# Cross-attention in a decoder layer: split keys and queries turned through DRAM to pairs of heads, and the row maxima spread over the sequence

**Profile.** One profiled execution on the slowest core, in us unless ns is written; L12 is line 12 of the kernel. 1 busy time (PEld: TensorE's weight loads), 2 busy tenths in 40 slices (PEclk: granted clock), 3 DMA queues, 4 the chain that ended last, 5 costly groups with the idle time before them and its releaser, 6 DMA issues. The chain is left out here.

```text
span 1415.5 us, 28664 instructions
## 1 busy us (share of the span) xinstructions
PE 1260.8 (89%) x9931; PEld 998.8 (71%) x9931; DVE 1007.8 (71%) x3422; ACT 586.9 (41%) x1106; POOL 642.0 (45%) x510
## 2 busy tenths in 40 slices
PE   5999999999869999999999999999999945899993
PEld 2566666666547777787877878878778734799992
DVE  6879888987646878878788787887878742344441
ACT  2323333333223554545545455554555422244441
POOL 1335454545444435434564645646365541344442
PEclk9999999999988999999999999999999977999997
DMA  4999900000000120212212221122212248744444
GB/s 131 214 208 214 211 0 1 0 1 1 1 26 22 59 71 16 73 63 69 73 38 82 75 72 61 51 82 71 76 33 68 74 157 302 207 79 78 81 65 116
DMA packets 83107, 117.53 MB, mean 83 GB/s; under 512 B 9097, under 2 KB 70486, under 8 KB 82902
## 3 DMA queue, kind: packets, MB, share of 16 engines
q1 hardware_dynamic: 62454, 94.06, 23.6%
q0 software_dynamic: 12304, 14.10, 6.0%
q10 hardware_dynamic: 8208, 7.53, 1.9%
HBM read 81.53 MB, written 64.09 MB: 103 GB/s over the span
## 5 line engine op out<-in xcount | busy, mean ns | idle before, releaser
L1312 DVE CUSTOM_DVE_ANT_0 scored<-psum_c,bias_row 100x362 f32<-100x362 f32 x512 | 261.5, 530 | 76.1 <-issue 71.6
L1142 ACT ACTIVATE probs<-psum_c 121x800 f32<-121x800 f32 (+1 forms) x192 | 161.1, 839 | 83.4 <-PE psum_c L982 82.0
L956 PE MATMUL psum_c<-keys,qb_hi 128*100 128x362 f32 x512 | 175.0, 368 | 12.4 <-DVE row_max L1312 9.6
L1976 POOL DMA_INDIRECT acc_scratch<-y,x x57 | 88.0, 1543 | 142.3 <-DMA acc_scratch<-y,x 111.5
L1230 POOL TENSOR_TENSOR rstd_c<-var_eps_c,neg_half_c 100x1 f32<-100x1 f32 x32 | 17.9, 559 | 280.6 <-DVE var_eps_c L1272 280.6
L979 PE MATMUL psum_c<-shift,shift_w 116*121 116x400 f32 (+1 forms) x384 | 141.4, 368 | 0.7 <-DVE shift L1321 0.7
L286 PE MATMUL psum_m<-u_t,w_in 128*128 128x400 f32 x320 | 130.3, 540 | 6.9 <-DVE acc L525 6.7
L981 PE MATMUL psum_c<-qb_hi,keys 128*121 128x400 f32 (+1 forms) x384 | 134.0, 349 | 0.0
L982 PE MATMUL psum_c<-qb_lo,keys 128*121 128x400 f32 (+1 forms) x384 | 132.9, 346 | 0.0
L1223 POOL TENSOR_TENSOR qb_hi<-q_hi,block 128x800 fp32r<-128x800 f32 x64 | 97.6, 1548 | 65.1 <-DVE q_lo L1299 65.1
L956 PEld LDWEIGHTS psum_c<-keys,qb_hi 128*100 128x100 f32 x512 | 82.6, 166 | 55.7 <-DVE row_max L1312 42.3
(11 more groups left out here) (225 smaller groups left out, 3158.8 us busy)
## 6 DMA issues: line engine op xcount, KB each, us to landing
slot_scratch<-in_empty SPq DMA_DIRECT2D x3, 8643.0 KB, 89.2
w_f<-split_scratch SPq DMA_DIRECT2D x8, 2048.0 KB, 17.5
ctx_raw<-in_ctx_t SPq DMA_DIRECT2D x32, 361.0 KB, 4.6
ws_raw<-in_w SPq DMA_DIRECT2D x16, 512.0 KB, 5.9
split_scratch<-ws_hi SPq DMA_DIRECT2D x16, 512.0 KB, 2.8
split_scratch<-ws_lo SPq DMA_DIRECT2D x16, 512.0 KB, 4.4
x<-slot_scratch ACTq DMA_DIRECT2D x57, 129.0 KB, 2.5
x_res<-in_x SPq DMA_DIRECT2D x8, 400.0 KB
```

Of the source, the lines that this page charges most:

```text
L956: pe.matmul(psum[0:L, KV + (h + 1) % 2, 0:CP], qb_hi[p][:, g, j * L:(j + 1) * L], keys[p][:, g, :], start=True, stop=True).then_inc(pe_max, 1)
L1142: act.activation(probs[pr][0:rows, c, :].rearrange("p (a b) -> p a b", a=2), psum[0:rows, SCORE + 2 * (i % 2):SCORE + 2 * (i % 2) + 2, 0:H ...
L1312: dve.tensor_tensor_reduce(out=scored[h % 2][:], in0=psum[0:L, KV + (h + 1) % 2, 0:CP], in1=bias_row[:], scale=1.0, scalar=-3e38, op0=ALU. ...
```

**Old kernel.**

- time, median of 3 runs: 1420.74 us (1416.58 to 1420.75)
- the profiled execution: 1417.31 us, span 1415.5 us
- busy over the span: PE 1260.8 us (89%), DVE 1007.8 (71%), POOL 642.0 (45%), ACT 586.9 (41%)
- busy in 700 to 800 us (cross-attention): PE 94.43 us of 100, DVE 82.76, ACT 52.71, POOL 49.44; granted clock 1.00
- DMA share in that stretch: 0.25, 81 GB/s
- row maxima of 18 sequences: 600 to 1000 us, 288 reductions on DVE of 530 ns

**Task.**

```python
def _L0_xattn_ref(queries, keys, values, mask, Wq, Wk, Wv, Wo):
    B, S, D, H = (1, 512, 256, 16)
    DK = D // H
    q = jnp.einsum('bsd,hdk->bhsk', queries, Wq)
    k = jnp.einsum('bsd,hdk->bhsk', keys, Wk)
    v = jnp.einsum('bsd,hdk->bhsk', values, Wv)
    attn = jnp.einsum('bhsk,bhtk->bhst', q, k) / jnp.sqrt(jnp.asarray(DK, q.dtype))
    attn = jnp.where(mask == 0, -jnp.inf, attn)
    p = jax.nn.softmax(attn, axis=-1)
    o = jnp.einsum('bhst,bhtk->bhsk', p, v)
    o = o.transpose(0, 2, 1, 3).reshape(queries.shape[0], queries.shape[1], -1)
    return jnp.einsum('bsd,ed->bse', o, Wo)
```

**Change tried.** Keys and queries are split into halves as before, now once each on 128 rows, stored to DRAM, and loaded back so that each pair of heads has 96 rows: high keys, low keys and high keys again, against high queries, high queries and low queries. The queries of a pair stand in 256 columns, the rest of which is zero. A half of a score step is then two matmuls of 256 columns, each for two heads, and the shift of 400. The maxima take the same 96 rows, so they hold all three terms. Keys and queries are projected two sequences ahead instead of one; key and value projections use one PSUM bank; the 16 maxima and their reductions are spread over the sequence. GpSimd's block queries and a small memset before each maximum are gone.

```diff
+PAIRS, PL = NH // 2, 2 * DK
+TERMS = 3
+QW = 256
...
-        qb_hi = pair("qb_hi", [P, NG, HG * L], F32R)
-        qb_lo = pair("qb_lo", [P, NG, HG * L], F32R)
-        keys = pair("keys", [P, NG, CP], F32R)
+        k_hi = sb("k_hi", [P, KD, CP], F32R)
+        k_lo = sb("k_lo", [P, KD, CP], F32R)
+        keys = pair("keys", [TERMS * PL, PAIRS, CP], F32R)
+        queries = pair("queries", [TERMS * PL, PAIRS, QW], F32R)
...
+        TURNS = TERMS + 2 * TERMS
+        ALONE = 6
+        KEY_TERM = (0, 1, 0)
+        QUERY_TERM = (0, 0, 1)
+        def max_bank(h):
+            return KV + 1 if h < ALONE else KV + (h - ALONE) % 2
...
+            def store_turn(m, p):
+                n = at(m, p)
+                if has(m, p, -2):
+                    sp.wait_ge(kq_in[p], 16 * TURNS * m)
+                sp.wait_ge(v_klo, KD * (n + 1))
+                for term, src in enumerate((k_hi, k_lo)):
+                    sp.dma_start(key_turn[p, term].rearrange("(k q) c -> q k c", q=P), src[:].bitcast(F32)
+                                 ).then_inc(k_out, 16)
+                sp.wait_ge(v_q, n + 1)
+                for term, src in enumerate((q_hi, q_lo)):
+                    sp.dma_start(query_turn[p, term].rearrange("(k q) l -> q k l", q=P), src[:].bitcast(F32)
+                                 ).then_inc(q_out, 16)
+
+            def load_turn(m, p):
+                n = at(m, p)
+                if has(m, p, -2):
+                    sp.wait_ge(pe_score, STEPS * (n - 1))
+                sp.wait_ge(k_out, 32 * (n + 1))
+                for i in range(TERMS):
+                    sp.dma_start(keys[p][PL * i:PL * (i + 1)].bitcast(F32),
+                                 key_turn[p, KEY_TERM[i]].rearrange("(r i) c -> i r c", i=PL)).then_inc(kq_in[p], 16)
+                sp.wait_ge(q_out, 32 * (n + 1))
+                for i in range(TERMS):
+                    for j in range(2):
+                        rows = slice(PL * i + DK * j, PL * i + DK * (j + 1))
+                        sp.dma_start(queries[p][rows, :, j * L:(j + 1) * L].bitcast(F32),
+                                     query_turn[p, QUERY_TERM[i]].rearrange("(r j d) l -> j d r l", j=2, d=DK)[j]
+                                     ).then_inc(kq_in[p], 16)
...
             def sequence(m, p):
-                if has(m, p, 3):
-                    m1, p1 = after(m, p, 1)
-                    sp.wait_ge(act_chi, at(m1, p1) + 1)
-                    sp.wait_ge(p_clo, at(m1, p1) + 1)
-                    load(*after(m, p, 3))
+                if has(m, p, 4):
+                    m2, p2 = after(m, p, 2)
+                    sp.wait_ge(act_chi, at(m2, p2) + 1)
+                    sp.wait_ge(p_clo, at(m2, p2) + 1)
+                    load(*after(m, p, 4))
+                if has(m, p, 2):
+                    store_turn(*after(m, p, 2))
+                    load_turn(*after(m, p, 2))
...
                 for half in halves:
                     g = 2 * pr + half
-                    out = psum[0:rows, SCORE + 2 * (i % 2) + half, 0:HG * L]
+                    out = psum[0:rows, SCORE + 2 * (i % 2) + half, :]
                     cols = slice(start, start + rows)
-                    pe.matmul(out, shift_w[:, g, cols], shift[p][:], start=True, stop=False)
-                    pe.matmul(out, keys[p][:, g, cols], qb_hi[p][:, g, :], start=False, stop=False)
-                    last = pe.matmul(out, keys[p][:, g, cols], qb_lo[p][:, g, :], start=False, stop=True)
+                    for j in range(2):
+                        pe.matmul(out[:, QW * j:QW * (j + 1)], keys[p][:, 2 * g + j, cols],
+                                  queries[p][:, 2 * g + j, :], start=j == 0, stop=False)
+                    if i == 0 and half == 0:
+                        pe.wait_ge(v_shift, n + 1)
+                    last = pe.matmul(score_pairs(out), shift_w[:, g, cols],
+                                     shift[p][:].rearrange("k (j l) -> k j l", j=2), start=False, stop=True)
...
                     if h == 0:
-                        pe.wait_ge(v_klo, KD * (n + 1))
...
+                        pe.wait_ge(kq_in[p], 16 * TURNS * (m + 1))
...
+                if aft:
+                    project_k(*aft, [0])
+                head(0)
+                if aft:
+                    norm_transposes(*aft)
+                scores(m, p, 0)
+                if aft:
+                    project_k(*aft, [1])
+                head(1)
...
                 for half in range(4):
-                    head(5 + half)
                     scores(m, p, 4 + half // 2, [half % 2])
+                    if half < 3:
+                        head(9 + half)
                 for g in range(1, NG):
-                    head(7 + 2 * g)
+                    head(11 + g)
                     mix_values(m, p, g)
-                    head(8 + 2 * g)
```

More of the change, by code:

```diff
@@ L645 @@
 VW = 32
+PAIRS, PL = NH // 2, 2 * DK
+TERMS = 3
+QW = 256
 MASKED = -1e30
 class CrossConstants:
-    LOADS = 12
+    LOADS = 11
     PIECES = 8
@@ L741, in prepare, with cross_block @@
             then(dve.memset(self.val[piece - 6][:, :, :, DK:DK + 1], 1.0))
-def cross_block(nc, x_res, x_out, constants, routing, split):
+def cross_block(nc, x_res, x_out, constants, routing, split, key_turn, query_turn):
     with ExitStack() as ctx:
@@ L763, in cross_block @@
         k = constants
[L764 removed]
+        wq, wo, w_hi, w_lo, ident = k.wq, k.wo, k.w_hi, k.w_lo, k.ident
         bias_row, shift_w, place, shift, keep_row = k.bias_row, k.shift_w, k.place, k.shift, k.keep_row
@@ L805, in cross_block @@
         v_q = sem("v_q")
-        p_qb = sem("p_qb")
+        p_zero = sem("p_zero")
+        k_out = sem("k_out")
+        q_out = sem("q_out")
+        kq_in = [sem(f"kq_in{i}") for i in range(2)]
         pe_k = sem("pe_k")
@@ L829, in cross_block, with max_earlier @@
         NC = len(ROWS)
-        HALVES = (slice(0, 64), slice(64, P))
+        TURNS = TERMS + 2 * TERMS
[4 more added lines that the diff above has]
+            return KV + 1 if h < ALONE else KV + (h - ALONE) % 2
+        def max_earlier(h):
+            return h - 1 if h < ALONE or h == ALONE + 1 else h - 2
         def after(m, p, k):
@@ L844, in pipeline, with q_psum, score_pairs @@
                 sequence(m, 1)
-        def q_psum(half):
-            return psum[half, MISC, 0:KD * L].rearrange("p (k l) -> p k l", k=KD)
-        max_t = psum[0:NH, SCORE, HG * L:HG * L + L]
+        def q_psum():
+            return psum[:, MISC, 0:KD * L].rearrange("p (k l) -> p k l", k=KD)
+        max_t = psum[0:NH, O, NG * L:NG * L + L]
+        def score_pairs(banks):
+            return banks.rearrange("p (j q) -> p j q", q=QW)[:, :, 0:2 * L]
         def has(m, p, k):
@@ L866, in _ @@
+            for n in range(2):
+                sp.wait_ge(act_chi, n + 1)
+                sp.wait_ge(p_clo, n + 1)
+                load(1, n)
+                store_turn(0, n)
+                if n == 0:
+                    sp.wait_ge(p_zero, 2)
+                load_turn(0, n)
             weights.load(sp, 0)
             def sequence(m, p):
-                if has(m, p, 3):
-                    m1, p1 = after(m, p, 1)
-                    sp.wait_ge(act_chi, at(m1, p1) + 1)
-                    sp.wait_ge(p_clo, at(m1, p1) + 1)
-                    load(*after(m, p, 3))
+                if has(m, p, 4):
[6 more added lines that the diff above has]
+                    load_turn(*after(m, p, 2))
@@ L901, in norm_transposes @@
                 pe.wait_ge(v_norm, n + 1)
-                if has(m, p, -3):
-                    pe.wait_ge(v_x2, n - 2)
-                elif has(m, p, -1):
+                if n >= 4:
+                    pe.wait_ge(v_x2, n - 3)
+                elif n >= 1:
                     pe.wait_ge(v_q, n)
@@ L917, in project_q, with project_k @@
                 last.then_inc(pe_q, 1)
-            def project_k(m, p):
+            def project_k(m, p, ks=range(KD)):
                 n = at(m, p)
                 pe.wait_ge(p_clo, n + 1)
-                if has(m, p, -1):
-                    pe.wait_ge(v_max, n * NH)
-                for k in range(KD):
+                if n >= 2:
+                    pe.wait_ge(v_max, NH * (n - 1))
+                if n == 1:
+                    pe.wait_ge(act_v, NC)
+                for k in ks:
                     cols = slice(k * P, (k + 1) * P)
+                    if k:
+                        pe.wait_ge(v_klo, KD * n + k)
                     for d in range(KD):
-                        last = split_product(psum[:, KV + k, 0:CP], w_hi[:, 0, d, cols], w_lo[:, 0, d, cols],
+                        last = split_product(psum[:, KV, 0:CP], w_hi[:, 0, d, cols], w_lo[:, 0, d, cols],
                                              ctx_hi[p][:, d, :], ctx_lo[p][:, d, :], d == 0, d == KD - 1)
@@ L932, in project_v @@
                 n = at(m, p)
-                if c < 2:
-                    pe.wait_ge(v_klo, KD * n + c + 1)
+                if c:
```

(186 more changed lines are left out.)

14 lines of the change are left out of this document (3 added, 11 removed).

**Effect.** Change in run time: +10.9%.

The changed kernel takes 1572.4 us (median, 1567.72 to 1575.26) against 1420.36 us before: a ratio of 1.1089, with a 95% interval of 1.106 to 1.1118. It is 152 us slower; between the two profiled executions the spans differ by 156.3 us.

What follows compares the result with a forecast made beforehand. TensorE, about 95% busy, was taken to set the cross-attention's pace; a stall of 4.2 us less 2.2 saved gives net 2.0 us a sequence, 64 us over 32, so 1484 us from 1420.36, range 1390 to 1560.

Steps and rivals of the forecast that it cites:

- that the transfers come too late, and by how much: Cross-attention: nine transfers need 9 to 10 us against some 5.3 us of cover, so TensorE stalls about 4.2 us a sequence.
- The steps named for the cover: Last scores to first maximum: 4.0 us, less 0.5 for maxima, plus project_out 1.0, turn 0.2, half key projection 1.0.
- 1536 packets of 86 ns on 16 engines: Late key and query transfers through DRAM: 8.2 us by the queue's mean packet, plus some 2 us from issue to landing.
- what the wait costs: TensorE in cross-attention: a stall of about 4.2 us less 2.2 saved, net 2.0 us a sequence, 64 us over 32.
- the size of the savings: Cross-attention on TensorE: 2.2 us a sequence saved, 71 us in all.
- shorter score matmuls: Score products: two of three matmuls in each of 12 halves shrink from 400 to 256 columns, saving 1.4 us a sequence.
- a wait of the output transposes that would go: TensorE's wait for the low queries, 14.4 us in 17 sequences, may go too, bringing the saving to 2.2 us a sequence.

**Why the change made the kernel slower, and where the prediction went wrong.**

**The main cause.** Keys and queries of the sequence after next are loaded back from DRAM into buffers that come free only at the last scores of the present sequence, and the spread maxima put their first use some 5 us later on TensorE, which works in order. The nine transfers need 9.8 us, so TensorE stands idle for 4.75 us in every sequence, and then runs at the half clock (1.2 instead of 2.4 GHz) for some 6 us. A sequence takes 26.76 us instead of 22.32, which is 137.6 us of the 156.3 by which the profiled spans differ. With the same transfers and the maxima moved back behind the third score step, the wait is gone, a sequence takes 20.90 us and the kernel 1388.9 us, 2% faster than before. The place of the maxima, with the PSUM banks in which they alternate, is worth 183.5 us.

**Right, in part by luck: that the transfers come too late, and by how much.** The forecast counted 9 to 10 us of transfers against 5.3 us of cover, the time from the last scores to the first use, and so a wait of 4.2 us; the cover in the trace is 5.1 us (710.79 to about 715.9), the transfers take 9.8 and the wait is 4.75 on average. The terms are less good than the sums. The steps named for the cover (4.0 - 0.5 + 1.0 + 0.2 + 1.0) add up to 5.7, not 5.3, which would have made the wait 3.8 us and the forecast some 1472 us. The transfers were 1536 packets of 86 ns on 16 engines, 8.2 us, and 2 us from issue to first landing, for which no row was given. With six of the nine transfers sent out early, the three that are left, half of the packets, still took 7.9 us, where this way of counting gives 4.1 + 2 = 6.1; the six took 1.9 us off, not 4.1. So the long transfers took longer than counted and the short ones less, and the two errors offset each other.

**Wrong: what the wait costs.** This is the step that failed. The forecast let TensorE go on at its old pace after each wait, so its sum was the wait less the savings, 2.0 us a sequence and 64 us in all. It is 4.44 us a sequence. In the step that was looked at closely, the granted clock was 0.51 from 719 to 726 us, against 1.00 on both sides, and matmuls of 362 columns started 0.30 us apart instead of 0.17. With the wait filled by 22 matmuls whose result is not used, the clock did not fall in 20 of 29 sequences, and from the first maximum to the next transfers these were 2.0 us shorter than without the filling. So the half clock costs some 2.0 us a sequence, beside the 4.75 of the wait itself. The kernel as a whole gained less, 1.0 us a sequence and 27.7 us in all, because in the other sequences the clock still fell and the transfers took 0.3 us longer.

**About right: the size of the savings.** The forecast took 1.4 us from shorter score matmuls and 0.8 us from a wait of the output transposes that would go, 2.2 us together. The old wait does go (14.4 us in 17 sequences, 4.1 in 14 after). With the maxima moved back, an early sequence takes 19.48 us for 21.83, 2.3 us less. Over all sequences that kernel saves only 1.42 us: since both halves of the key projection now use one PSUM bank, the second waits there for the split of the first, some 1.0 us a sequence. In the changed kernel TensorE does not wait there, and the three terms give the measured step: 4.75 of wait and 2.0 of half clock, less 2.3 saved, are 4.45 us for the 4.44 measured, though the 2.0 and the 2.3 are each read from a part of the sequences alone.

**Missing: the start of the pipeline.** Two sequences are now projected, stored and loaded before the first scores, and the first transpose of the row maxima, which ends the start, comes at 455.0 us instead of 433.9. TensorE's clock is 0.50 from 420 to 440 us and 0.51 from 440 to 460, where it was 0.66 and 1.00. This is about 18 us more before the first step, beside 2.7 us by which the part begins later (first key projection at 415.85 for 413.11 us). How the 18 divide between the second projection, the transfers and the clock, no run shows. The forecast had nothing for it.

Together, a step is 2.44 us dearer than forecast: 0.55 from the longer wait, 2.0 from the clock, less 0.1 from the savings. Over 31 steps that is 76 us; with the 62 that the forecast had for them and 19 at the two ends (21.1 us at the start, 2.4 less behind the last step) it is the 156 us between the profiled spans.

**Not the cause: the traffic.** With the maxima moved back, the kernel moves as much through DRAM in a shorter time (176 GB/s for 139, DMA share 0.69 for 0.53) at a clock of 0.99 and with no wait of TensorE for a transfer in the cross-attention.

**The number of transfers counts, but does not decide.** With a third query buffer, so that six of the nine go out early, the wait fell to 2.75 us, a sequence to 24.22 us and the kernel to 1495.84 us, still 5.8% slower than before. The Trainium skill, "DMA: Bandwidth & Descriptors", section "Rules for kernel authors", says that transfers under 64 KB are mostly overhead; the trace does not show it here, since the six of 50 KB each, 300 of the 1386 KB, account for 1.9 us of the window of 9.8, about their share of the bytes.

**What to carry to other kernels.**

When a detour through DRAM is added to a pipeline, look for the two events that bound it: the one that frees the buffer and the first use in the order of the engine's program. If the time between them is shorter than the transfers, move the use back or add a buffer before anything else is tuned; spreading work evenly over the sequence can be what closes the window. And price a periodic wait of TensorE with the stretch at half clock behind it, read from the granted clock of the windows after such a wait, not with the wait alone: here 2.0 us beside 4.75.

**What the runs showed of the hardware.**

VectorE's normalisation of a sequence became four times faster without being touched (ns: least, median, longest). Before:

```profile
L1279 DVE TENSOR_SCALAR normed_c<-x_res,mean_var_c,rstd_c x17: 1714/1721/1724, 618.0 to 976.7; 100x256 f32<-100x256 f32 x17
```

After:

```profile
L1349 DVE TENSOR_SCALAR normed_c<-x_res,mean_var_c,rstd_c x14: 407/409/410, 625.0 to 977.0; 100x256 f32<-100x256 f32 x14
```

In the kernel before, GpSimd's block queries start within 0.1 us of it, at 618.05 for 618.01; in the changed kernel, which has none, no GpSimd instruction overlaps it:

```profile
618.01 1.71 DVE L1279 TENSOR_SCALAR normed_c<-x_res,mean_var_c,rstd_c 100x256 f32<-100x256 f32 x1
...
618.05 3.04 POOL L1223 TENSOR_TENSOR qb_hi<-q_hi,block 128x800 fp32r<-128x800 f32 x2 [1.83 <-DVE q_lo L1299]
```

The Trainium skill, "SBUF — State Buffer", section "SBUF: two separate sides", says that VectorE and GpSimd share a pair of ports which one of them holds for a whole instruction. The two traces agree with it (1721 ns beside GpSimd's work, 409 without), but no run took that work away by itself. What it is worth in time was not measured; before the change TensorE waited for VectorE some 1.0 us a sequence (18.4 us in 18, for the low queries and the maxima), and it can have given back no more than that.
